# A twelve-layer decoder in one launch: three routed layers share a block with the attention behind them, and the latent norms move one step earlier

### Which function is being tuned?

```python
x = x + _L0_ffn_ref(_layernorm(x, axis=-1), ...)    # 2 of 8 experts, GELU
x = x + _L1_attn_ref(_layernorm(x, axis=-1), ...)   # rotary attention, 16 heads of 64, two output maps
...
x = x + _L1_ffn_ref(_layernorm(x, axis=-1), ...)    # 1 of 8 experts with a capacity
x = x + _L2_attn_ref(_layernorm(x, axis=-1), ...)   # latent attention: RMS norm of each head's queries and keys
...
x = x + _L2_ffn_ref(_layernorm(x, axis=-1), ...)    # 2 of 8 experts, gated
x = x + _L3_attn_ref(_layernorm(x, axis=-1), ...)   # scores times a table of distances, causal
```

### What does the change do?

The stages of a group now share one block: a routed layer and the attention behind it are one block in three places (L0f with L1a, L1f with L2a, L2f with L3a). The turns of `h` wait for the tiles that they read (`h_ready`) and no longer for the end of a block. The last quarter's inverse root (`invert_last`) goes to the attention's GpSimd stream: ahead of the keys in the latent stage and ahead of all in the rotary one, behind the first tile's keys in the decay stage. The experts' results return into `att` and `hn` instead of the arena. The rotary stage turns one quarter before its first projection and the others during tiles 0 and 1, through two banks. In the latent stage sums and means come ahead of the normalising, the norms come in step 2 instead of 3, keys are normed, turned and taken before queries, and the turn stands ahead of the step's turn of probabilities. The diff is cut; lines whose indent alone changes, and lists of semaphores, are left out.

```diff
+def wait_tiles(engine, h_ready, count):
+    if h_ready is not None:
+        engine.wait_ge(h_ready, count)
...
 def attention(c, n, ...):
-    with nc.Block() as block:
+    h_ready, invert_last = c.h_ready, c.invert_last
+    block = c.block
...
         def turn(q):
             if rms:
                 pe.wait_ge(r.ready, HT * (q + 1))
+            else:
+                wait_tiles(pe, h_ready, HT * (q + 1))
...
         def latent_turn(q):
             pe.wait_ge(l.copied, HT * (q + 1))
             pe.wait_ge(s.vx_ready, values_taken(q + 1))
-            pe.wait_ge(l.q_normed, HT * (q + 1))
-            for t in tiles_of(q):
-                last = pe.transpose(c.ps[:, 6, tok(t % HT)], c.att[:, t], c.w("ident"))
-            last.then_inc(s.q_ps, 1)
             pe.wait_ge(l.k_added, HT * (q + 1))
             for t in tiles_of(q):
                 last = pe.transpose(c.ps[:, 7, tok(t % HT)], c.hn[:, t], c.w("ident"))
             last.then_inc(s.k_ps, 1)
+            pe.wait_ge(l.q_normed, HT * (q + 1))
+            for t in tiles_of(q):
+                last = pe.transpose(c.ps[:, 6, tok(t % HT)], c.att[:, t], c.w("ident"))
+            last.then_inc(s.q_ps, 1)
...
             if k < nt:
                 scores(k)
+            if latent and ahead < quarters and step == 3:
+                latent_turn(ahead)
...
-                if latent and step == 3:
-                    latent_turn(ahead)
...
         def take_maps(t):
-                act.wait_ge(l.k_added, t - 3)
+                act.wait_ge(l.q_normed, t - 3)
...
+            if latent and ahead < quarters and step == 3:
+                take_keys(ahead)
+                take_queries(ahead)
             if k < nt:
                 weights(k)
...
-                if latent and step == 3:
-                    take_queries(ahead)
-                    take_keys(ahead)
...
+        if invert_last and latent:
+            invert_last(g)
         for k in range(nt + behind):
             if k < nt:
                 spread_keys(k)
+            if invert_last and not latent and k == 0:
+                invert_last(g)
...
         def latent_norms(q):
-            for t in tiles_of(q):
-                v.tensor_tensor(heads(c.att[:, t]), heads(maps(t)[:, 0:D]),
-                                bcast(rms_of(t)[:, 0:HEADS], 2, HD), ALU.mult).then_inc(l.q_normed, 1)
...
+            for t in tiles_of(q):
+                v.tensor_tensor(heads(c.att[:, t]), heads(maps(t)[:, 0:D]),
+                                bcast(rms_of(t)[:, 0:HEADS], 2, HD), ALU.mult).then_inc(l.q_normed, 1)
...
             if k < nt:
                 shift(k)
+            if latent and ahead < quarters and step in (1, 2):
+                for t in range(HT * ahead + 2 * step - 2, HT * ahead + 2 * step):
+                    latent_sums(t)
+            if latent and ahead < quarters and step == 2:
+                latent_means(ahead)
...
             if not rms and 0 <= k - lag - 3 < nt:
                 scale(v, following, c.x, c.h, k - lag - 3)
-            if latent and ahead < quarters:
-                if step in (1, 2):
-                    for t in range(HT * ahead + 2 * step - 2, HT * ahead + 2 * step):
-                        latent_sums(t)
-                if step == 2:
-                    latent_means(ahead)
-                if step == 3:
-                    latent_norms(ahead)
+            if latent and ahead < quarters and step == 2:
+                latent_norms(ahead)
...
 def routed_experts(c, n, top, gated):
     following = unit_norm(c, 1)
+    c.h_ready = following.normed
+    c.invert_last = lambda g: invert(c, g, following, QUARTERS - 1, HT)
...
-    y_back = c.room(0, 2 * top).rearrange("p (k t d) -> p k t d", k=top, t=NT)
+    y_back = (c.att, c.hn)
...
-        for q in range(QUARTERS):
+        for q in range(QUARTERS - 1):
             invert(c, g, following, q, HT)
...
 def rotary_attention(c):
     @block.tensor
     def _(pe):
-            for q in range(QUARTERS):
-                for t in tiles_of(q):
-                    last = pe.transpose(c.ps[:, q, tok(t % HT)], c.h[:, t], c.w("ident"))
-                last.then_inc(s.turned_ps, 1)
-            pe.wait_ge(s.turned, QUARTERS)
-            pe.wait_ge(c.loaded["L1_qkv"], 16)
+        def turn(q):
+            pe.wait_ge(h_ready, HT * (q + 1))
+            if q >= 2:
+                pe.wait_ge(s.turned, q - 1)
+            for t in tiles_of(q):
+                last = pe.transpose(c.ps[:, 6 + q % 2, tok(t % HT)], c.h[:, t], c.w("ident"))
+            last.then_inc(s.turned_ps, 1)
...
         def project_values(t, half):
+            if t % HT == 0:
+                pe.wait_ge(s.turned, t // HT + 1)
...
         def weigh_values(t):
             pe.wait_ge(s.probsT_ready, 2 * t + 2)
+            if t == 0:
+                pe.wait_ge(s.turned, QUARTERS)
...
+        turn(0)
+        pe.wait_ge(c.loaded["L1_qkv"], 16)
         project_values(0, 0)
         project_values(0, 1)
         for t in range(NT + 2):
...
             if t < NT:
                 project(t, 1)
+            if t < 2:
+                turn(t + 1)
...
             if t < NT:
                 scores(t)
+            if t == 1:
+                turn(3)
...
     @block.gpsimd
     def _(g):
-            c.begin(g)
+        invert_last(g)
...
+GROUPS = (("L0a",), ("L0x",), ("L0f", "L1a"), ("L1x",), ("L1f", "L2a"), ("L2x",), ("L2f", "L3a"), ("L3x",), ("L3f",),
+          ("L3m",))
...
+def run_together(c, group):
+    c.turn_over()
+    c.h_ready, c.invert_last = None, None
+    with c.nc.Block() as c.block:
+        @c.block.gpsimd
+        def _(g):
+            c.begin(g)
+        for n in group:
+            STAGES[n](c)
```

More of the change, by code:

```diff
@@ new lines, in _, with take_turned, take_keys, take_queries @@
+    @block.scalar
+    def _(act):
+        def take_turned(q):
+            act.wait_ge(s.turned_ps, q + 1)
+            act.copy(c.hT[:, quarter(q)], c.ps[:, 6]).then_inc(s.turned, 1)
+        def take_keys(q):
+            act.wait_ge(s.k_ps, q + 1)
+            if q >= 2:
+                act.wait_ge(s.kx_ready, HT * (q - 1))
+            if bias:
+                act.activation(keys(q), c.ps[:, 7], ACT.Identity, bias=c.w(n + "_bk")).then_inc(s.keys_ready, HT)
+            else:
+                act.copy(keys(q), c.ps[:, 7]).then_inc(s.keys_ready, HT)
+        def take_queries(q):
+            act.wait_ge(s.q_ps, q + 1)
+            if q >= 2:
+                act.wait_ge(s.scores_ps, HT * (q - 1))
+            if bias:
+                act.wait_ge(s.bias_scaled, 1)
+                act.activation(queries(q), c.ps[:, 6], ACT.Identity, bias=c.scaled_bias[:], scale=q_scale)\
+                    .then_inc(s.q_ready, HT)
+            elif latent:
+                act.activation(queries(q), c.ps[:, 6], ACT.Identity, scale=c.w("L2a_qn")).then_inc(s.q_ready, HT)
+            else:
+                act.copy(queries(q), c.ps[:, 6]).then_inc(s.q_ready, HT)
+        def take_values(q):
+            act.wait_ge(s.v_ps, q + 1)
+            if q >= 2:
+                act.wait_ge(s.o_ps, HT * (q - 1))
+            ring = slice(HT * (q % 2), HT * (q % 2) + HT)
+            for u in range(2):
+                act.copy(c.vx[part(u), ring].rearrange("p t b j n -> p (t b) j n")[:, :, :, u * 9:u * 9 + HD],
+                         c.ps[part(u), 7].rearrange("p (g j d) -> p g j d", j=HEADS // 2, d=HD))\
+                    .then_inc(s.vx_ready, 1)
+        def take_maps(t):
+            act.wait_ge(l.maps_ps, t + 1)
+            if t >= 4:
+                act.wait_ge(l.q_normed, t - 3)
+            if t >= 8:
+                act.wait_ge(s.o_ps, t - 7)
+            act.copy(maps(t), maps_ps(t)).then_inc(l.copied, 1)
+            for u in range(2):
+                act.copy(c.vx[part(u), t % 8, :, :, u * 9:u * 9 + HD],
+                         c.ps[part(u), 6 + t % 2, 384:512].rearrange("p (b j d) -> p b j d", b=2, d=HD))\
+                    .then_inc(s.vx_ready, 1)
+            act.wait_ge(l.copied, t + 1)
+            act.activation(squares(t), maps(t)[:, 0:2 * D], ACT.Square).then_inc(l.squared, 1)
+        def take_roots(q):
+            act.wait_ge(l.means, q + 1)
+            act.activation(of_tiles(q, 1), of_tiles(q, 0), ACT.Sqrt).then_inc(l.root, 1)
+        def weights(k):
+            act.wait_ge(s.shifted, k + 1)
+            act.activation(buf(k), buf(k), ACT.Exp, scale=exp_scale).then_inc(s.probs_ready, 1)
+        take_turned(0)
+        if latent:
+            for t in tiles_of(0):
+                take_maps(t)
+            take_roots(0)
+            take_keys(0)
+            take_queries(0)
+        else:
+            take_keys(0)
+            take_queries(0)
+        for k in range(nt + lag + 2):
+            ahead, step = k // HT + 1, k % HT
+            if k == 0 and not latent:
+                take_values(0)
+            if ahead < quarters and step == 0:
+                take_turned(ahead)
+            t = k - lag
+            if 0 <= t < nt:
```

(370 more changed lines are left out.)

3029 lines of the change are left out of this document (1303 added, 1726 removed).

### What did one profiled run look like?

One profiled execution on the slowest core, in us unless ns is written; L12 is line 12 of the kernel. 1 busy time (PEld: TensorE's weight loads), 2 busy tenths in 40 slices (PEclk: granted clock), 3 DMA queues, 4 the chain that ended last, 5 costly groups with the idle time before them and its releaser, 6 DMA issues. The chain is left out here.

```text
span 1687.0 us, 35618 instructions
## 1 busy us (share of the span) xinstructions
PE 1181.3 (70%) x14040; PEld 892.7 (53%) x14040; DVE 1055.2 (63%) x2869; ACT 627.3 (37%) x1475; POOL 615.5 (36%) x694
## 2 busy tenths in 40 slices
PE   7982528838999879664467754199927885776778
PEld 5652417736878646553244643178814551563556
DVE  4889611145999748833667598234349947866672
ACT  2541113314777736221545331012205433543443
POOL 3437344431233235443132224723333433334320
PEclk9995559967999869777777765589969876877878
DMA  8900036523000078031000100345410000000000
GB/s 265 149 2 2 19 97 178 182 89 74 3 3 3 3 97 109 7 92 51 1 1 1 26 1 4 99 136 169 162 50 1 1 2 1 1 2 1 1 2 26
DMA packets 72010, 89.13 MB, mean 53 GB/s; under 512 B 5823, under 2 KB 59138, under 8 KB 71200
## 3 DMA queue, kind: packets, MB, share of 16 engines
q1 hardware_dynamic: 65824, 76.89, 19.2%
q0 software_dynamic: 6016, 9.93, 1.7%
HBM read 56.55 MB, written 32.69 MB: 53 GB/s over the span
## 5 line engine op out<-in xcount | busy, mean ns | idle before, releaser
L757 POOL TENSOR_TENSOR arena<-arena,small 128x1024 f32<-128x1024 f32 x80 | 153.9, 1929 | 132.2 <-ACT arena L639 86.8
L372 POOL TENSOR_SCALAR var_eps<-moments 128x1 f32<-128x1 f32 (+1 forms) x136 | 35.7, 263 | 358.8 <-DVE moments L365 358.7
L687 ACT ACTIVATE arena<-arena 128x1024 f32<-128x1024 f32 x80 | 84.6, 1058 | 129.4 <-DVE arena L831 129.3
L554 PE MATMUL ps<-arena,q 64*64 64x512 f32 x640 | 102.4, 713 | 38.7 <-issue 20.7
L564 PEld LDWEIGHTS ps<-small,arena 128*128 128x128 f32 x640 | 79.3, 155 | 71.7 <-issue 37.8
L564 PE MATMUL ps<-small,arena 128*128 128x128 f32 x640 | 97.9, 302 | 13.7 <-ACT arena L687 10.6
L712 ACT COPY arena<-ps 128x512 f32<-128x512 f32 x160 | 87.0, 588 | 54.7 <-PE ps L564 54.0
L1598 PEld LDWEIGHTS ps<-expert_ring,arena 128*128 128x128 f32 (+1 forms) x864 | 104.5, 192 | 2.9
L1598 PE MATMUL ps<-expert_ring,arena 128*128 128x128 f32 (+1 forms) x864 | 104.7, 275 | 0.0
L576 PE MATMUL ps<-vx,arena 128*64 128x18 f32 x2560 | 96.2, 219 | 0.4 <-DVE x L845 0.4
L576 PEld LDWEIGHTS ps<-vx,arena 128*64 128x64 f32 x2560 | 88.1, 147 | 15.0 <-issue 12.0
(11 more groups left out here) (359 smaller groups left out, 2896.5 us busy)
## 6 DMA issues: line engine op xcount, KB each, us to landing
expert_ring<-L2f_in SPq DMA_DIRECT2D x23, 704.0 KB
expert_ring<-L0f_in SPq DMA_DIRECT2D x23, 578.0 KB
slots_L0f<-blank SPq DMA_DIRECT2D x1, 8385.0 KB, 56.4
slots_L2f<-blank SPq DMA_DIRECT2D x1, 8385.0 KB, 58.6
small<-small_in SPq DMA_DIRECT2D x1, 4231.5 KB, 19.0
expert_ring<-L1f_in SPq DMA_DIRECT2D x8, 512.0 KB
arena<-slots_L0f SPq DMA_DIRECT2D x23, 129.0 KB
arena<-slots_L2f SPq DMA_DIRECT2D x23, 129.0 KB
```

The costliest lines, as they stand in the source:

```text
L554: last = pe.matmul(c.ps[part(b), m], c.q[part(m), at:at + S], kx(t)[part(m), b * 512:(b + 1) * 512], start=True, stop=True)
L687: act.activation(buf(k), buf(k), ACT.Exp, scale=exp_scale).then_inc(s.probs_ready, 1)
L757: g.tensor_tensor(kx(t).rearrange("p (b h k) -> p b h k", b=2, k=S), bcast(of_tile, 2, HEADS // 2), bcast(bcast(c.w("head_of_row"), 2, S), ...
```

### How long did it take before?

| | before |
|---|---|
| median of 3 runs | 1687.92 us (1681.69 to 1688.03) |
| profiled execution, its own time | 1688.84 us |
| its span in the trace | 1687.0 us |
| TensorE busy | 1181.3 us, 70% |
| VectorE busy | 1055.2 us, 63% |
| ScalarE busy | 627.3 us, 37% |
| GpSimd busy | 615.5 us, 36% |
| mean granted TensorE clock | 0.789 |

### What did the forecast say?

VectorE was taken as the engine everything waits for at the four changed places. Terms of 10.4 + 8.1 + 9 + 13.5 = 41 us, nearly all reaching the end, gave 1648 us, range 1638 to 1661.

### What happened to the run time?

New time over old: 0.9842, so faster.

| | before | after |
|---|---|---|
| median | 1687.97 us (4 runs, 1681.69 to 1701.43) | 1661.49 us (4 runs, 1660.41 to 1675.22) |
| span of the profiled execution | 1687.0 us | 1660.7 us |
| TensorE, VectorE, ScalarE, GpSimd busy | 1181.3, 1055.2, 627.3, 615.5 us | 1188.7, 1058.3, 626.4, 616.4 us |
| mean granted TensorE clock | 0.789 | 0.787 |

The ratio of after to before is 0.9842, with a 95% interval of 0.9804 to 0.9881: 26.5 us faster by the medians, where 40 had been forecast. No engine's busy time moved by more than 7.4 us, and ScalarE's alone fell (by 0.9): waits went, not work.

A forecast was written before the change was run, and what follows sets the result against it.

The forecast's parts named there:

- Rotary join: Before the rotary stage: VectorE's idle wait until the first projection is in PSUM goes, 10.4 us gained.
- Latent join: Before the latent stage: chain from first turn to norms starts 8 us earlier, keys before queries save 0.9; together about 9 us.
- Decay join: Before the decay attention: VectorE's idle wait until the first scores goes, 8.1 us gained.
- under VectorE's remaining adds and norms: Rotary and decay joins: turns, projections, keys and first scores need only h's first quarter, so both waits go, 10.4 and 8.1 us.
- Quarter boundaries of the latent stage: Inside the latent stage: VectorE's 6.0 us idle at each of three boundaries shrinks by 4.5 us, 13.5 us in all.
- the turn, spread and scores of the next quarter run under a whole shift: Latent boundaries: with norms one step earlier, this work hides under three 1.2 us operations and the small work behind.
- The 1.5 us that I took back at a boundary: Latent boundaries: estimated loss per boundary for waiting on the root and for probability turns queued behind the latent turn.
- The stages behind stay bounded as before: Stages after the changed places: their bounds stay, so nearly all of the 41 us reaches the end.
- The strongest case for the other side: Latent stage and joins: TensorE starves VectorE every step, late first scores make joins worthless, about 1697 us; slower given 0.02.

### Why was the prediction wrong: ScalarE's order of copies, and two engines that slow each other, took nearly a third of the forecast gain?

The measured gain, 26.5 us (1687.97 to 1661.49 us, ratio 0.9842, interval 0.9804 to 0.9881), comes mainly from joining the routed layers with the attention behind them: with the joins alone undone the kernel took 1681.01 us, 0.9979 of before (0.9941 to 1.0017). The forecast was 1648 us, from 1638 to 1661: the direction was right, the size was not, and the time fell just outside the range. Term by term:

- **Rotary join, 10.4 us forecast: right.** From the last add to `x` to the first rotary product 14.19 us became 3.69, and VectorE's wait of 10.41 us vanished: 10.5 us. The first turns and projections ran under VectorE's remaining adds, as argued. With the joins undone a wait of 8.46 us came back, so 1.95 us of it does not hang on the join.
- **Latent join, 9 us forecast: right in size.** From the last add to the first row maximum 28.9 us became 19.6: 9.3 us. The forecast had 8 us from the earlier start and 0.9 from writing keys ahead of queries. With the joins undone and the keys still first the stretch took 29.8 us, so the 0.9 does not show there; that the sum came so near is in part luck.
- **Decay join, 8.1 us forecast, 4.5 us measured.** The idle time went, as forecast, but the step by which the work runs "under VectorE's remaining adds and norms" took that overlap to be free. GpSimd's spread of the keys (the product that lays them out over the heads) now runs while VectorE scales the last quarter of `h`, and four scalings took 4.31 us instead of 1.12. With the next spreads held until `h` was written they took 1.12 us, and the first product came 4.14 us after the last add instead of 7.34. The Trainium skill ("SBUF — State Buffer", section "Who interferes with whom") says that VectorE and GpSimd share a pair of ports to SBUF, that whichever engine takes it first keeps it for its whole instruction, and that a `tensor_scalar` in a two-port mode that comes second is held off until then. The trace agrees in its durations: the group of four took 4.31 us beside 3.77 us for two spreads, and the longest of the four scalings took 1.94 us, the shortest 0.33. Which port it is no run here shows.
- **Quarter boundaries of the latent stage, 13.5 us forecast (4.5 each), 4.8 us measured from the first to the last row maximum (121.5 to 116.7 us).** This is the largest miss. At each of the three VectorE had waited 6.0 us for the next quarter's first scores. The norms did move ahead of a whole shift (VectorE's three operations on a tile's scores), but the step that "the turn, spread and scores of the next quarter run under a whole shift" failed on ScalarE. It copies the keys in program order behind two copies of turned probabilities, and TensorE turns those only behind the turn of the next quarter's keys and queries: at the third quarter ScalarE stood idle for 7.75 us, until 855.03, and the keys lay ready from 853.29 to 856.48 us while it waited for the probabilities and copied them. With the two copies of keys and queries moved ahead, and nothing else, VectorE's idle times at the three boundaries went from 3.63, 2.13 and 2.50 us to 0.47, none and none. The stage then took 107.6 us from the first to the last row maximum, 13.9 less than before: the forecast's mechanism, at about its forecast size. The 1.5 us that I took back at a boundary for the root and the turned probabilities went almost wholly on the root that ScalarE takes for the norms (waits of 2.38, 0.96 and 0.96 us). I had seen that the probability turns stood behind the turn of keys and queries on TensorE, and priced that; I had not followed the same queue on ScalarE.
- **"The stages behind stay bounded as before": not each of them.** The four terms as measured sum to 10.5 + 9.3 + 4.5 + 4.8 = 29.1 us, and the spans differ by 26.3. The other 2.8 us are the net of larger shifts, both ways, in stretches whose own code is the same: the stretch behind the last row maximum of the latent stage became 3.0 us longer (11.96 to 14.94), the decay stage 3.4 us longer, the causal attention 6.0 us shorter (below).

The strongest case for the other side, TensorE starving VectorE through the whole latent stage and joins that give nothing (its 1697 us was not worked out), did not come: the latent stage became shorter, the rotary stage's first product followed the last scaling of `h` without a wait, and so did the decay stage's.

### What carries over to other kernels?

When a piece of work is moved earlier, follow it through the program order of every engine that it passes, not only of the one that waited: an engine that shows idle time can still be held by an earlier instruction of its own. When two stages are overlapped, look at which engines become busy together for the first time; a stretched duration, 4.31 us where 1.12 is usual, takes a gain back without any idle time in the trace. And price a join by the chain that is hidden under the remaining work: at two of the three joins the sum held to 0.3 us.

### What did the runs show of the hardware?

The same code ran at another granted clock of TensorE in the joined kernels. Here is the stretch from the last weighings to the end of the decay stage, in windows before (first) and after (second); the columns are the stretch, its us, PE, PEld (weight loads), DVE, ACT and POOL busy with counts, granted clock, DMA share and GB/s:

```profile
1360.00:1371.00 11.00, 9.44 (x126) 7.33 (x124) 6.20 (x26) 3.96 (x9) 3.16 (x8) 0.86 0.01 1
```

```profile
1335.00:1349.00 14.00, 13.48 (x123) 11.10 (x120) 4.85 (x19) 2.84 (x8) 3.16 (x8) 0.50 0.01 2
```

For about as many matmuls (126 and 123) TensorE was busy 9.44 us at a clock of 0.86, and 13.48 us at 0.50, the lower of its two levels (1.2 GHz). Ahead of it TensorE had been busy for all of the 10 us from 1350 before (clock 0.62 there, and 1.00 from 1360 to 1364), and for 8.12 of the 10 us from 1325 after (clock 0.67). With the joins undone the clock there was 0.86, like before; with the copies of the keys moved ahead, and with the spreads held back, it was 0.50, like after. From its first product to its last add the decay stage took 107.3 us before, 106.7 with the joins undone, and 110.7 to 110.8 in the changed kernel and both of its joined variants. The stretch behind the last row maximum of the latent stage took 11.96 us at a clock of 0.90 before and 14.94 at 0.65 after. Another stage with unchanged code, the causal attention near the end, went the other way, 106.1 us before to 100.1 after; with the joins undone it took 106.2, in the two joined variants 103.2 and 100.1. In the decay tail VectorE waits for TensorE (2.70 us for one weighing after); why the clock falls there in the joined kernels was not tried. Such shifts are as large as a term of the forecast, so a gain of 3 us is better read in its stage than in the whole time.

VectorE and GpSimd also slow each other in the other direction: at the decay join one spread of keys on GpSimd took 3.46 us beside adds to `x` on VectorE, which kept their 1.14 us for four; a spread takes 1.9 us on average.
